# A decoder layer on one core: attention pipelined over the turns of a state-space scan

**Profile.** The page is one execution under the profiler, slowest core; times in us unless marked ns, Lnnn a source line. Parts: engine busy times, 40 slices in busy tenths (PEclk is TensorE's granted clock), DMA queues, the critical chain, the costliest instruction groups (busy, mean ns, idle before and its releaser), DMA issues.

```text
span 1525.9 us, 25030 instructions
## 1 busy us (share of the span) xinstructions
PE 1169.4 (77%) x6387; PEld 757.4 (50%) x6388; DVE 895.8 (59%) x1545; ACT 631.6 (41%) x1121; POOL 679.1 (45%) x554
## 2 busy tenths in 40 slices
PE   2676997998899898889989888855600799999950
PEld 1233665665566566556646654643500465555620
DVE  5995567657656765775576577477675233333325
ACT  4565555555455555545555554443444111111100
POOL 0006676577567657856765785300048000000026
PEclk8787978888787788878778886867555899999985
DMA  9804676766676576766566666354323222232238
GB/s 343 285 3 139 147 175 162 151 145 177 156 146 164 162 150 148 178 156 145 167 157 148 151 178 157 125 200 148 103 81 144 76 75 76 69 82 69 76 95 263
DMA packets 119492, 220.24 MB, mean 144 GB/s; under 512 B 13376, under 2 KB 22080, under 8 KB 119472
## 3 DMA queue, kind: packets, MB, share of 16 engines
q1 hardware_dynamic: 106432, 188.81, 48.0%
q0 software_dynamic: 5120, 16.78, 3.4%
q10 hardware_dynamic: 7920, 14.42, 2.5%
HBM read 186.68 MB, written 33.29 MB: 144 GB/s over the span
## 4 chain that ended last, share of the span: by engine, by line
PE 61%; DVE 15%; issue 13%; ACT 4%; POOL 3%; DVEq 1%; DMA 1%; ACTq 1%; SPq 0%; POOLq 0%
PE bank L961 11%; PE bank L974 8%; PE bank L927 7%; PE bank L1140 7%; PE bank L1123 5%; PE bank L1124 5%; PE bank L945 4%; DVE h L1285 3%; PE bank L964 3%; PE bank L947 2%; POOL o_r L576 2%; PE bank L1024 2%; DVE mx L1296 2%; DVE dBu L1268 1%; PE bank L1067 1%
## 5 line engine op out<-in xcount | busy, mean ns | idle before, releaser
L520 POOL TENSOR_TENSOR hC<-h,Cs 128x512 f32<-128x512 f32 x256 | 324.5, 1270 | 260.3 <-DVE h L1285 256.6
L1285 DVE TENSOR_TENSOR_SCAN h<-bank,dBu 128x512 f32<-128x512 f32 x256 | 307.9, 1213 | 35.5 <-ACT bank L700 33.5
L700 ACT ACTIVATE bank<-delta,negA 128x512 f32 x256 | 177.0, 691 | 216.7 <-DVE h L1285 216.7
L961 PE MATMUL bank<-qz,kf 128*128 128x512 f32 (+3 forms) x512 | 214.4, 503 | 14.4 <-issue 14.4
L927 PE MATMUL bank<-identF,hC 128*128 128x128 f32 x1024 | 191.2, 322 | 0.0
L737 ACT ACTIVATE pT<-bank 128x512 f32<-128x512 f32 (+3 forms) x256 | 112.0, 438 | 175.1 <-PE bank L964 173.5
L974 PEld LDWEIGHTS bank<-vf,pT 128*128 128x128 f32 x1280 | 173.9, 195 | 1.4
L974 PE MATMUL bank<-vf,pT 128*128 128x33 f32 x1280 | 170.3, 266 | 0.0
L576 POOL DMA_INDIRECT o_r<-slots_y,slot x32 | 33.5, 1046 | 300.4 <-DMA slots_y<-e_y 291.0
L513 POOL TENSOR_TENSOR dBu<-du,Bs 128x512 f32<-128x512 f32 x128 | 162.7, 1271 | 9.3 <-POOL delta L499 3.1
L927 PEld LDWEIGHTS bank<-identF,hC 128*128 128x128 f32 x1024 | 145.3, 176 | 21.7 <-issue 21.7
(11 more groups left out here) (208 smaller groups left out, 1770.8 us busy)
## 6 DMA issues: line engine op xcount, KB each, us to landing
Bs<-bc_rows SPq DMA_DIRECT2D x256, 256.0 KB, 4.0
Cs<-bc_rows SPq DMA_DIRECT2D x256, 256.0 KB, 4.5
slots_x<-zeros SPq DMA_DIRECT2D x1, 9984.0 KB, 35.6
e_x<-slots_x SPq DMA_DIRECT2D x39, 256.0 KB, 3.0
slots_y<-e_y ACTq DMA_DIRECT2D x39, 256.0 KB, 3.3
wg<-in_wg_t SPq DMA_DIRECT2D x8, 704.0 KB, 9.0
wu<-in_wu_t SPq DMA_DIRECT2D x8, 704.0 KB, 8.9
w_stage<-in_w_attn_t SPq DMA_DIRECT2D x4, 1024.0 KB, 9.6
```

What stands on the lines that cost most here:

```text
L520: nc.gpsimd.tensor_tensor(hC[:, n % NHC], h[:, n % NH], Cs[n % NCC][:], ALU.mult).then_inc(hC_done, 1)
L700: nc.scalar.activation(ps_dA[(n + 2) % NDA][:], delta[:, nx % 2], ACT.Exp, scale=negA[:, nx % NG, (n + 2) % NST:(n + 2) % NST + 1]).then_i ...
L961: mm(ps_sc[i % 2][:, 0:w], kf[:, kt * P:(kt + 1) * P], qz[hh % 2][:, kt * P:S], start=True, stop=False, skip_group_check=True)
L1285: v.tensor_tensor_scan(h[:, n % NH], ps_dA[n % NDA][:], dBu[:, n % NDB], 0.0, ALU.mult, ALU.add).then_inc(scan_done, 1)
```

**Old kernel.**

- median of 3 runs: 1525.38 us (1524.04 to 1526.51)
- the profiled execution, its time and its span: 1527.82 us, 1525.9 us
- mean granted TensorE clock: 0.802
- TensorE matmul busy: 1169.4 us, 77%
- TensorE weight load busy: 757.4 us, 50%
- VectorE busy: 895.8 us, 59%
- ScalarE busy: 631.6 us, 41%
- GpSimd busy: 679.1 us, 45%
- chain of work that ended last: TensorE 61%, VectorE 15%, issue 13%, ScalarE 4%

**Task.**

```python
def attn(x):                        # 16 heads of 32 channels
    q, k, v = (bitlinear(x, w) for w in (w_q, w_k, w_v))
    a = einsum('bhsd,bhtd->bhst', q, k) / sqrt(32)
    a = softmax(where(causal, a, -1e30))
    return bitlinear(einsum('bhst,bhtd->bhsd', a, v), w_o)

def ssm(ctx, z):                    # 512 channels, 16 states
    u = silu(conv(in_proj_w @ ctx) + conv_b)
    dt_lo, B, C = split(x_proj_w @ u)
    delta = softplus(dt_proj_w @ dt_lo + dt_proj_b)
    # per state n, along the 512 tokens:
    #   h_n = h_n * exp(delta * A_n) + (delta * u) * B_n ;  y += h_n * C_n
    return (y + D * u) * silu(z)

x = x + attn(layernorm(x))
x = x + ssm(ctx, layernorm(x))
x = x + experts(layernorm(x))
```

**Change tried.** The work of a turn is laid out anew. The next turn's q, k and v projections, the 16 row maxima of its scores and their transposition are spread among the steps of this turn, so that S transposed, exponentials and values start at step 1 instead of step 8. qf, kf, vf and mT have two copies, one per parity of the turn, and the loop runs over pairs of turns. One PSUM bank (`ps_x`) now takes in order the projections, the delta projection, twelve fills of scores and the transposed maxima; S transposed has two banks, the values of two heads share one. S transposed is computed for two heads at a time, each from its own 32 rows of q and k; the zeroed copies of q are gone. The last three sums of y of a turn run in the first steps of the next. The C buffers go from 8 to 4. The first turn's projections, fills and maxima stand ahead of the loop, and the last turn does those of a turn that isn't used.

```diff
-MAX_STEP = [[m for m in range(16) if 1 + m // 3 == n] for n in range(NST)]
-AT_STEP = [[i for i in range(16) if 8 + i // 2 == n] for n in range(NST)]
-QZ_STEP = {3: [0], 4: [1], 10: [2], 12: [3]}
-HEAD_STEP = [11, 13, 14, NST]
-DVE_DBU = [1, 3, 5, 7, 9, 11, 13, 15]
+FILLS = [(hh, qts) for hh in range(HG) for qts in ((0, 2), (1,), (3,))]
+FILL_STEP = {5: [0], 6: [1, 2], 7: [3, 4], 8: [5], 9: [6], 10: [7], 11: [8], 12: [9], 13: [10], 14: [11]}
+S_STEP = {1: 0, 2: 1, 4: 2, 6: 3, 8: 4, 9: 5, 11: 6, 13: 7}
+PV_STEP = {2: 0, 3: 1, 5: 2, 7: 3, 9: 4, 10: 5, 12: 6, 14: 7}
+HEAD_STEP = {8: 0, 15: 1}
+DVE_DBU = [3, 4, 5, 9, 10, 11, 12, 13]
...
-NDA, NDB, NBB, NCC, NH, NHC, NPT = 2, 4, 4, 8, 4, 4, 3
+NDA, NDB, NBB, NCC, NH, NHC = 2, 4, 4, 4, 4, 4
...
-        ps_misc, ps_sc, ps_o, ps_y, ps_du, ps_dA = bank[0], bank[1:3], [bank[0], bank[3]], bank[4], bank[5], bank[6:8]
-        ps_k, ps_v, ps_max = bank[1], bank[2], bank[1:4]
+        ps_x, ps_s, ps_o, ps_y, ps_du, ps_dA = bank[0], bank[1:3], bank[3], bank[4], bank[5], bank[6:8]
...
+            def fill(t, i):
+                hh, qts = FILLS[i]
+                if i == 0:
...
+                else:
+                    pe.wait_ge(max_done, t * 16 + MAXES[i])
...
+            project_k(0)
+            project_v(0)
+            for i in range(NF):
+                fill(0, i)
+            max_t(0)
+            with pe.Fori(0, TURNS // 2) as pair:
+                for c in range(2):
+                    it = pair * 2 + c
+                    nx = it + 1
...
+                    def scores_t(j):
+                        kt, w = j % TB, S - j % TB * P
+                        if j == 0:
+                            pe.wait_ge(mT_ev, it + 1)
+                        pe.wait_ge(exp_done, it * 16 + 2 * j + 2)
+                        heads = [slice((j // TB * 2 + q) * HD, (j // TB * 2 + q + 1) * HD) for q in range(2)]
+                        for q, r in enumerate(heads):
+                            mm(ps_s[q][:, 0:w], kf[r, c, kt * P:(kt + 1) * P], qf[r, c, kt * P:S],
+                               start=True, stop=False, skip_group_check=True)
+                        for q, r in enumerate(heads):
+                            mm(ps_s[q][:, 0:w], shift[r], mT[r, c, kt * P:S], start=False, stop=False, skip_group_check=True)
+                        for q in range(2):
+                            last = mm(ps_s[q][:, 0:P], identB[:], maskK[:], start=False, stop=True, skip_group_check=True)
+                        last.then_inc(st_ps, 1)
...
+                    for n in range(NST):
+                        if n == 0:
+                            project_q(nx)
+                        if n == 1:
+                            project_k(nx)
+                        if n in PV_STEP:
+                            values(PV_STEP[n])
+                        if n in S_STEP:
+                            scores_t(S_STEP[n])
+                        if n == 2:
+                            project_v(nx)
...
+                        for i in FILL_STEP.get(n, [])[:1]:
+                            fill(nx, i)
                         accumulate(n - LAG)
...
+                        for i in FILL_STEP.get(n, [])[1:]:
+                            fill(nx, i)
+                        if n == NST - 1:
+                            max_t(nx)
```

```diff
+                        for i in FILL_STEP.get(n, [])[:-1]:
+                            maxima(it + 1, i)
...
                         v.tensor_tensor_scan(h[:, n % NH], ps_dA[n % NDA][:], dBu[:, n % NDB], 0.0,
...
+                        for i in FILL_STEP.get(n, [])[-1:]:
+                            maxima(it + 1, i)
+                        if n in HEAD_STEP:
+                            heads_out(HEAD_STEP[n])
```

More of the change, by code:

```diff
@@ L57 @@
 F16 = mybir.dt.float16
-MAX_STEP = [[m for m in range(16) if 1 + m // 3 == n] for n in range(NST)]
-AT_STEP = [[i for i in range(16) if 8 + i // 2 == n] for n in range(NST)]
-QZ_STEP = {3: [0], 4: [1], 10: [2], 12: [3]}
-HEAD_STEP = [11, 13, 14, NST]
-DVE_DBU = [1, 3, 5, 7, 9, 11, 13, 15]
+FILLS = [(hh, qts) for hh in range(HG) for qts in ((0, 2), (1,), (3,))]
+FILL_STEP = {5: [0], 6: [1, 2], 7: [3, 4], 8: [5], 9: [6], 10: [7], 11: [8], 12: [9], 13: [10], 14: [11]}
+NF = len(FILLS)
+MAXES = [sum(len(q) for _, q in FILLS[:i]) for i in range(NF + 1)]
+S_STEP = {1: 0, 2: 1, 4: 2, 6: 3, 8: 4, 9: 5, 11: 6, 13: 7}
+PV_STEP = {2: 0, 3: 1, 5: 2, 7: 3, 9: 4, 10: 5, 12: 6, 14: 7}
+HEAD_STEP = {8: 0, 15: 1}
+SOFT_STEP = {5: [0], 6: [1], 7: [2], 8: [3]}
+DVE_DBU = [3, 4, 5, 9, 10, 11, 12, 13]
 POOL_DBU = [n for n in range(NST) if n not in DVE_DBU]
@@ L583, in _ @@
             own = Chain(act, act_own)
-            for free, count in ((exp_done, 1), (y_ev, 1), (f_trev, 2), (f_rowev, 1), (f_inev, 2),
+            for free, count in ((exp_done, 2), (f_trev, 2), (f_rowev, 1), (f_inev, 2),
                                 (f_xdev, 1), (f_silu, 2), (j_trev, 2), (j_ntev, 2), (d_ey[0], 16),
@@ L683, in _, with attend_q, attend_k, attend_v @@
             act.wait_ge(vf_ones, 1)
+            def attend_q(t, c):
+                act.wait_ge(q_ev, t + 1)
+                nc.scalar.activation(q16[:], qf[:, c], ACT.Copy).then_inc(q16_done, 1)
+            def attend_k(t, c):
+                act.wait_ge(k_ev, t + 1)
+                nc.scalar.activation(k16[:], kf[:, c], ACT.Copy).then_inc(k16_done, 1)
+            def attend_v(t, c):
+                act.wait_ge(v_ps, t + 1)
+                act.wait_ge(pv_done, (t - 1) * NPAIR + 2)
+                apart(act, act_steps)
+                for u in range(TB):
+                    ins = nc.scalar.activation(vf[:, c, u, :, 0:HD],
+                                               ps_x[:, u * P:(u + 1) * P].rearrange("p (h d) -> p h d", d=HD),
+                                               ACT.Identity, scale=dqv[:, bass.ds(t % TURNS // NG * TB + u, 1)])
+                ins.then_inc(v_ev, 1)
+            def attend_m(t, c):
+                act.wait_ge(mT_ps, t + 1)
+                nc.scalar.activation(mT[:, c], ps_x.bitcast(BF16)[:, 0:S], ACT.Copy).then_inc(mT_ev, 1)
+            attend_q(0, 0)
+            attend_k(0, 0)
+            act.wait_ge(v_ps, 1)
+            for u in range(TB):
+                ins = nc.scalar.activation(vf[:, 0, u, :, 0:HD],
+                                           ps_x[:, u * P:(u + 1) * P].rearrange("p (h d) -> p h d", d=HD),
+                                           ACT.Identity, scale=dqv[:, u:u + 1])
+            ins.then_inc(v_ev, 1)
             act.wait_ge(dt_done, 1)
@@ L689, in _ @@
             nc.scalar.activation(ps_du[:], du[:, 0], ACT.Copy).then_inc(dup_done, 1)
[L690 to L742, removed]
@@ L743, in _, with exponentials, y_out @@
+            attend_m(0, 0)
+            def exponentials(it, j, c):
+                w = S - j % TB * P
+                act.wait_ge(st_ps, it * NPAIR + j + 1)
+                act.wait_ge(pv_done, it * NPAIR + j + 1)
+                for q in range(2):
+                    nc.scalar.activation(pT[:, j % 2, q, 0:w], ps_s[q][:, 0:w], ACT.Exp).then_inc(exp_done, 1)
+            def y_out(it):
+                act.wait_ge(y_acc, it * NST + LAG + NHC)
                 apart(act, act_steps)
                 nc.scalar.activation(uy[:, it], ps_y[:], ACT.Copy).then_inc(y_ev, 1)
+            with act.Fori(0, TURNS // 2) as pair:
+                for c in range(2):
+                    it = pair * 2 + c
+                    g = it % NG
+                    for n in range(NST):
+                        if n == NST - 2:
+                            act.wait_ge(dt_done, it + 2)
+                        act.wait_ge(scan_done, it * NST + n + 2 - NDA + 1 + NDB)
+                        nx = it if n < NST - 2 else it + 1
+                        apart(act, act_steps)
+                        nc.scalar.activation(ps_dA[(n + 2) % NDA][:], delta[:, c if n < NST - 2 else 1 - c], ACT.Exp,
+                                             scale=negA[:, nx % NG, (n + 2) % NST:(n + 2) % NST + 1]).then_inc(dA_done, 1)
+                        if n == 0:
+                            act.wait_ge(dt_done, it + 1)
+                            apart(act, act_steps)
+                            nc.scalar.activation(Du[:], uy[:, it + 1], ACT.Identity,
+                                                 scale=par[:, g, DC + 2:DC + 3]).then_inc(Du_done, 1)
+                        if n == 1:
+                            nc.scalar.activation(dt_wc[:], dt_w[:, bass.ds((it + 1) % NG * P, P)], ACT.Copy).then_inc(dtw_ev, 1)
+                            attend_q(it + 1, 1 - c)
+                        if n == 2:
+                            attend_k(it + 1, 1 - c)
+                        if n == LAG:
+                            y_out(it)
+                            attend_v(it + 1, 1 - c)
+                        if n == 7:
+                            act.wait_ge(y_acc, it * NST + LAG + 3 + NHC)
+                        for part in SOFT_STEP.get(n, []):
```

(163 more changed lines are left out.)

196 lines of the change are left out of this document (67 added, 129 removed).

**Estimate beforehand.** The prediction took the order, maxima first and everything needing them after, to bound the turn. It summed 1525 - 166 (sixteen turns) + 25 (ahead of the loop) = 1384 us, went slightly above to 1395 us, range 1330 to 1470.

**After the run.** Slower: a run takes 11.1% more time than it did.

The kernel became slower: a median of 1696.28 us (1685.56 to 1700.6, 4 runs) against 1525.6 us before (1524.04 to 1526.51, 4 runs). The ratio is 1.111, with a 95% interval from 1.106 to 1.116. The profiled execution has a span of 1683.6 us against 1525.9 us, 157.7 us more.

The account below looks back on a forecast made before the run.

Parts of the forecast that it names:

- The sum: TensorE's turn: 30 us of full-clock work at clock 0.75 is 40 us, plus some 3 us for the shared bank.
- 30 us of full-clock work: TensorE, per turn: about 35 us of full-clock work before, less about 5 us from S transposed with two heads side by side.
- a mean clock of 0.75: TensorE in the new turns: the granted clock assumed, making 40 us of the 30 us of work.
- 43 were forecast: Length of a new turn in us, 10.4 us saved sixteen times, 166 us in all.
- The saving of S transposed: S transposed, 13.4 us a turn at the mixed clock: two heads side by side may halve it, about 5 us at full clock.
- The way to the other side: TensorE spread thin stays at 0.50: 60 us a turn, 1655 us with the part ahead; slower had chance 0.09.
- The waits: The single bank that fills and maxima share in turns: some 3 us added to each turn.
- The part ahead of the loop: First turn's projections and twelve fills with nothing beside them: about 1.6 us per fill with maxima, plus projections, some 25 us.
- the forecast's starting point: The old turn of 53.4 us is bound by its order: maxima first, everything that needs them after.
- The floor of 36 us a turn: VectorE and GpSimd each have 36 us of work a turn, the new floor once the order is gone.

**Why the prediction was wrong.**

**The main cause.** The forecast was 1395 us, and the kernel took 1696.28 us, mainly because the new S transposed reads 32 rows of the array where the old one read 128, and with that TensorE's granted clock in the turns fell from 0.81 to 0.62. The old kernel with this one thing put in, its order and waits untouched, took 1932.96 us instead of 1527.67 us, and the second half of its turn ran at 0.50 instead of 0.92. In the new kernel S transposed put back on 128 rows alone gave 1671.95 us, at a clock of 0.77; with the fills of scores for the row maxima (on 32 rows in both kernels) on 128 as well it took 1568.92 us, at 0.88: 127 us of the 171 us that the change lost. The added time of a turn, 8.7 us, is matmul busy time (54.6 against 46.3 us); TensorE's idle time hardly changed (7.2 against 6.7 us). Why the clock stays down is not shown. Every edit that changed the rows also changed how often products on 32 and on 128 rows follow one another, and behind one on 32 rows the next starts some 0.1 us later; the two were not tested apart.

**The step that failed.** The sum took 30 us of full-clock work per turn and divided it by a mean clock of 0.75, which gave 40 us. The clock had no row of its own. It was read out of the two halves of a turn of before, one of dense work at 1.00 and one of maxima and waits at 0.50, as if waiting alone told them apart. The trace of before already spoke against that, in the half with the maxima (a window and its length, busy us of TensorE, its weight loads, VectorE, ScalarE and GpSimd, then the granted clock and the DMA's share and GB/s):

```profile
456.00:460.00 4.00, 4.00 (x13) 2.17 (x13) 3.95 (x6) 1.33 (x2) 2.58 (x3) 0.50 0.68 219
```

TensorE is busy for 4.00 of 4.00 us here, and for all of the next 4 us too, at 0.50. The halves also differ in rows: S transposed went through 128 in the dense one, the fills through 32 in the other. The forecast counted the products on 32 rows only as a saving and kept a clock near that of before for them. Of the 61.75 us measured where 43 were forecast, the clock is the largest part: at 0.62 the 30 us take 48 us instead of 40. The work was counted too low as well: busy time times clock, a rough measure, is 34 us, which adds 6 us, and the idle time of 7.2 us instead of 3 adds 4.

**The saving of S transposed was right, and was paid back.** Two heads side by side were to halve its time. At the half clock two heads of 512 columns took 2.08 us, where the same two one after the other on 128 rows took 3.73 us; in the short stretches where the kernel after has the full clock, 1.13 us. But for most of a turn the clock went with it: on 128 rows at the full clock both heads took 1.97 us, and everything around them ran twice as fast, 16 products with v in 1.97 instead of 3.62 us, four transposes into y in 0.61 instead of 1.06 us. In rows of TensorE by time, the kernel after:

```profile
352.57 2.08 PE L1036 MATMUL bank<-qf,kf 32*128 32x512 f32 x4
...
355.95 1.06 PE L1024 MATMUL bank<-identF,hC 128*128 128x128 f32 x4
357.92 3.62 PE L1053 MATMUL bank<-vf,pT 128*128 128x33 f32 x16 [0.91 <-DVE xa L1376]
```

and the same kernel with S transposed on 128 rows, at the half clock, and its products with v in the next turn, at the full clock:

```profile
414.71 3.73 PE L1036 MATMUL bank<-qf,kf 128*128 128x512 f32 x4
...
455.22 1.97 PE L1053 MATMUL bank<-vf,pT 128*128 128x33 f32 x16 [0.81 <-ACT pT L727]
```

and with the fills on 128 rows as well and ScalarE doing its exponentials first:

```profile
406.39 1.97 PE L1037 MATMUL bank<-qf,kf 128*128 128x512 f32 x4
...
408.73 0.61 PE L1025 MATMUL bank<-identF,hC 128*128 128x128 f32 x4
```

That products in different row groups run at the same time is what the Trainium skill states ("TensorE: Matmul & The Clock Gate", Part 3: Packing small matmuls — row/col tiling). The trace agrees, with 2.08 against 3.73 us.

**The way to the other side was named, with the wrong reason.** The prediction's slower case was 60 us a turn and 1655 us in all, for work "spread thin" that never earns the full clock; measured were 61.75 us and 1696.28 us. That the numbers come so near is in part luck: the mean clock was 0.62 and not 0.50, but the work was 34 us and not 30. And the work was not thin: TensorE was busy 24.68 of 24.70 us in a stretch that stayed at 0.50. The same page of the Trainium skill ("TensorE: Matmul & The Clock Gate", Why this matters for your kernels) advises to keep TensorE continuously busy for full throughput; here that was not enough, and the measurement decides. The case got 9 chances in 100, too few, because nothing in the sum asked what would keep the clock up once the old S transposed was gone.

**The waits were sized at 3 us a turn; they are not why the kernel is slower, but the forecast would have failed by them too.** TensorE idles 7.2 us in a turn, against 6.7 us before. ScalarE doing exponentials and the copy of the maxima first took idle time to 4.3 us and the kernel only to 1662.09 us. The waits count once the clock is up: with all products on 128 rows TensorE is busy 41.6 us a turn, close to the 40 us of the sum, but idles 13.0 us instead of 3, and the same edit of ScalarE's order then takes another 54 us, from 1568.92 to 1514.5 us. Even then 9.4 us a turn stay idle, spread over many waits, and the 1395 us are far.

**The part ahead of the loop was sized at 25 us.** The first scan shows 18.9 us. Of the 157.7 us between the two spans, 143.5 us more lie in the turns, and 4.7 us less behind them.

**Was the order worth anything?** Hardly: that the old order bounds the turn, the forecast's starting point, is not borne out at equal rows either. With every product of the turns on 128 rows in both, the new order took 1568.92 us and the old one 1498.14 us; with ScalarE's exponentials first the new one's turn is level with the old (51.1 and 51.3 us), and the kernel took 1514.5 us. The floor of 36 us a turn from VectorE and GpSimd was reached by none of these kernels; the shortest turn was 51.1 us. These three times are of one execution each; the runs of the kernel after differ by 15 us among themselves, so that 1514.5 us is behind 1498.14 us is not shown. What would bring the turn down to that floor was not tried.

**What to carry to other kernels.**

Before a product is cut to fewer rows of the array, read the granted clock of the stretch that it carries: the saving is one instruction's, the clock is that of everything around it, and here the old kernel lost 405 us by that edit alone. When two stretches run at different clocks, list all in which they differ, the rows and forms of the products as well as the gaps, before one of them is taken for the reason, and look for a window that one of the reasons does not fit. And when a wait is found on a slow engine, ask what it would cost on a fast one: the same reordering of ScalarE's work was worth 1.2 us a turn at 0.62 and 3.6 us at 0.88.

**What the runs showed of the hardware that was not expected.**

TensorE can be busy, by its records, for 53.10 of 54.00 us and stay at a granted clock of 0.50 all the while, with S transposed on 32 rows; with the same products on 128 rows the stretch took 27.5 us at 0.92. In the old kernel the copied q held nothing but zeros in 96 of those 128 rows, so passing zeros through was enough to make the difference here. Fills of scores on 128 instead of 32 rows, with records as long and nothing else edited, raised the clock of the old kernel's turns from 0.81 to 0.87 and of the new one's, with S transposed on 128 rows, from 0.77 to 0.88. A fill on 32 rows between products on 128 also kept the next product back: it started 0.22 us after a fill of 128 columns instead of 0.11, both at 0.50, and the busy time of the profile does not show this as a gap. How few rows it takes, whether these hold-ups have a part in the clock, and how the products around them count, these runs do not tell.
